# TensorE computes 27 products that nobody reads, in four waits of the head and the tail

## The chip, the core and the metric

The kernel runs on one core of one Trainium2 chip. The metric is the device time of one execution in microseconds (us), from three timed runs; a trace of one further execution, taken by the hardware profiler, shows where that time goes. TensorE (PE in the rows, with its weight loads as PEld) runs at one of two clocks that the chip grants it, 1.2 or 2.4 GHz; the profile gives the granted clock of a stretch as a share of the higher one, so 0.50 is 1.2 GHz and 1.00 is 2.4 GHz.

## The reference

Sixteen sequences of 512 tokens with 256 channels pass through four layers, each added to its input. What bears on the change, cut short:

```python
x = x + rwkv_block(layernorm(x))      # "mixing": keys, values, receptances, a scan over time, w_output,
                                      # then a channel mix with squared relu
x = x + experts(layernorm(x))         # 2 of 8 experts; only the first 1024 tokens (sequences 0 and 1) differ from bias
x = x + recurrence(layernorm(x))      # conv of 4 taps, two gates, h = a * h + b over time, W_out, rms norm
x = x + experts(layernorm(x))         # the same experts again

# inside rwkv_block, per sequence:
k, v, r = mix_k @ w_key, mix_v @ w_value, mix_r @ w_recept
x = x + (wkv(k, v) * sigmoid(r)) @ w_output
# inside recurrence, per sequence:
out = hs @ W_out.T ; out * rsqrt(mean(out * out) + eps) * gamma
```

## The kernel before, in words

The program is written by hand for five engines. Each engine has a list of steps, cut into turns -1 to 16, and works through its list strictly in that order; semaphores hold a step until its inputs are there. A turn takes one sequence through the mixing layer, one or two through the recurrence, and up to four tiles of 128 expert tokens. TensorE's list is the one that the change adds to. It has no free choice of order: whatever stands in front of a step has to be through first.

The PSUM has eight banks of 512 float32 columns. Banks 0 and 1 take transposes and row products (`bank_t`, `rows_t`), banks 2 to 4 are a ring for column products, banks 5 and 6 (`rows4`) collect the value products of the channel mix, bank 7 serves the experts. The first of those value products comes in turn 1, and the last reader of banks 5 and 6 is VectorE's `combine_last`, which signals `comb` "a" for sequence 15 in turn 16.

The first 60 us are one chain, since there is one sequence to work on at first. For sequence 0, TensorE transposes the normalised input (`transposes_in(0)`, line 2293), ScalarE evicts it, VectorE mixes neighbouring tokens (line 3335), TensorE makes keys, values and receptances (line 2298: 12 float32 products of 512 columns), VectorE scans over time (`weights_ahead`, lines 3416 and 3419, waits for TensorE's second key product; `surpluses`, `beta_sums` and so on follow), ScalarE makes the exponentials, VectorE writes the mixture (`gated`, line 3486), TensorE multiplies by w_output (`outputs(0)`, line 2311), VectorE adds the residual (`residual_mid`, line 3491) and normalises (line 3514), and TensorE transposes again (`transposes_mid(0)`). In between TensorE has `routing_spread()` and `transposes_in(1)` for sequence 1. After `transposes_mid(0)` come `keys(1)` (line 2304), and from there TensorE always has something to do.

The end is one chain again: sequence 15's recurrence. `gate_products(15)` (line 2304) make the gates, ScalarE and VectorE turn them into decays and inputs, VectorE scans (`recur(15)`, line 3569), TensorE multiplies by W_out (`rec_products(15)`, line 2311), ScalarE sums squares (line 1364), VectorE scales and adds (lines 3574, 3584, 3695). Beside it GpSimd gathers the experts' results (`picking(1, 0)` and `picking(1, 1)`, line 936) and VectorE adds them to sequences 0 and 1 (`merge(1, 0)` right behind `recur(15)`, `merge(1, 1)` at the very end, line 3673), from where they are stored.

A float32 product (`nc.tensor.matmul` on float32 operands) appears in the trace as two rows on PE and two weight loads; the 12 products of line 2298 are 24 rows.

`merge_bias(f, b)` (line 864) is a GpSimd DMA that adds the bias to the rows of sequence b before expert round f is merged into them. Both of round 1 wait for the same event, the experts' normalised rows, and count on the same semaphore, `biased`; `merge(1, 0)` waits for the count that the first of the two completes, `merge(1, 1)` for that of the second.

Of the kernel before, what the change touches and what calls it, by code (L numbers as in the profile page):

```python
# [11 lines left out]
B, T, D = 16, 512, 256  # L12
# [113 lines left out]
def last_rec(i):  # L126

    return sum(t <= i for t in REC_TURN) - 1
# [20 lines left out]
def hybrid_kernel(nc, x, vecs, bias_row, gamma_row, w_key, w_value, w_recept, w_output, f_w_key, f_w_recept,  # L149
                  f_w_value, w_r_t, w_i_t, w_out_t, expert_weights, expert_indices, w1, w2, out):  # L150
    ctx = ExitStack()
    with ctx:
        def sb(name, shape, dt=F32):
            return ctx.enter_context(nc.sbuf_tensor(name, shape, dt))

        def sem(name):
            return ctx.enter_context(nc.semaphore(name))

        def steps(name, names, runs):
            return Steps(sem(name), names, runs)  # L160
# [4 lines left out]
        ident = sb("ident", [P, P])  # L165
# [13 lines left out]
        fwr = sb("fwr", [P, DC, D])  # L179
# [68 lines left out]
        kvr_whole = space[:, DC * FF + 2 * DC * D:DC * FF + 5 * DC * D].rearrange("p (g c n) -> p g c n", g=3, c=DC)  # L248
# [47 lines left out]
        psum = ctx.enter_context(nc.psum_tensor("psum", [P, 8, T], F32))  # L296
# [18 lines left out]
        kvr_loaded = sem("kvr_loaded")  # L315
# [4 lines left out]
        weights_loaded = sem("weights_loaded")  # L320
# [55 lines left out]
        comb = steps("comb", ["a", "g"], B)  # L376
# [60 lines left out]
        def rows_of(b):  # L437
            return xf[:, TC * b:TC * (b + 1), :] if b < NB else rows_ring[:, (b - NB) % NX]
# [310 lines left out]
        def _(pool):  # L749
# [98 lines left out]
            def keep2(b):  # L848
                pool.wait_ge(zsum.sem, zsum.count(b, "z"))
                await_step(pool, plus_bias, b - NB, "b")  # L850
                pool.dma_start(rows_of(b).rearrange("p c d -> p (c d)"), z[:].rearrange("p c d -> p (c d)"), accum_op=ALU.add)\
                    .then_inc(plus_z.sem, 16)
# [7 lines left out]
            def merge_bias(f, b):  # L860
                pool.wait_ge(experts_hat.sem, experts_hat.count(f, f"h{NCH - 1}"))
                if (f, b) == (0, 0):
                    pool.wait_ge(bias_spread, TC * 16)
                pool.dma_start(rows_of(b).rearrange("p c d -> p (c d)"), bias_rows, accum_op=ALU.add).then_inc(biased.sem, 16)
# [28 lines left out]
            def mean_power(p):  # L893
                pool.wait_ge(fin.sem, fin.count(p, "ms"))
                power(rms[:], msq[:], fin_pow.sem)
# [18 lines left out]
            def norm_power(f):  # L914
                await_step(pool, lnf, f, "v0")
                pool.tensor_tensor(rstd[3][:, 0:NCH], varis[3][:, 0:NCH], half_neg[:, 0:NCH], ALU.pow).then_inc(experts_rstd, 1)
# [170 lines left out]
            def turn_11():  # L1087
                norm_power(1)
                keep2(10)
                keep1(11)  # L1090
                scaled_input(7)
                gather(NT)
                merge_bias(1, 1)
                norm1(12)
                mean_power(7)
                gather(NT + 1)
                norm3(8)
                residual(7)
                next_gather(11, 'b')
                next_gather(11, 'c')  # L1100
                keep2(11)
                norm3(9)
                norm2(11)
                scaled_input(8)
                mean_power(8)

            def turn_12():
                keep1(12)
                combine(10)
                keep3(8)  # L1110
                residual(8)
                next_gather(11, 'd')
                next_gather(12, 'b')
                norm1(13)
                norm3(10)
                keep3(10)
                merge_bias(1, 0)
                keep3(9)
                scaled_input(9)
                norm2(12)  # L1120
                next_gather(12, 'c')
                next_gather(12, 'd')
                mean_power(9)
                residual(9)
# [1162 lines left out]
        def _(pe):  # L2287
# [27 lines left out]
            def freed(consumer, run, name):  # L2315
                await_step(pe, consumer, run, name)

            def transposes_in(b):
                pe.wait_ge(hat1.sem, hat1.count(b, f"h{TC - 1}"))
                transposes(xhat[0], tr_in)  # L2320

            def transposes_mid(b):
                pe.wait_ge(hat2.sem, hat2.count(b, f"h{TC - 1}"))
                transposes(xhat[1], tr_mid)
# [11 lines left out]
            def keys(b):  # L2336
                if b == 0:
                    pe.wait_ge(kvr_loaded, 3 * 16)
                elif b == 1:
                    pe.wait_ge(kvr_split_lo, 1)  # L2340
                if b:
                    pe.wait_ge(key_lo.sem, key_lo.count(b - 1, "lo"))
                else:
                    pe.wait_ge(mix1.sem, mix1.count(b, "k1"))
                for c in range(DC):
                    await_step(pe, gates_out, last_rec(b - 1) - (last_rec(b - 1) in LATE), ("r1", "i0")[c])
                    await_step(pe, relu, b - 2, ("f5", "f6")[c])
                    columns_of(ring[f"k{c}"], b, 0, c, xk, key_parts)
# [71 lines left out]
            def rec_products(p):  # L2420
                pe.wait_ge(rec.sem, rec.count(p, "h1"))
                rows(rows_t, rec_sets[set_of(p)].hs, gwo, DC, rproj)
# [52 lines left out]
            def two_down(n):  # L2475
# [8 lines left out]
                        last.then_inc(half_down.sem, 1)  # L2484
                last.then_inc(tiles_done, 1)

            def routing_spread():
                pe.wait_ge(masks_made, 18)
                pe.wait_ge(route.sem, route.count(0, "idx"))
                for k in range(TOPK):  # L2490
                    nc.tensor.matmul(bank_e[:, 0:P], spread[k], choice_f[:, k, :], start=k == 0, stop=k == TOPK - 1)
                nc.tensor.matmul(bank_e[:, P:P + 1], experts_before, ones, start=True, stop=True).then_inc(route_pe.sem, 1)
# [23 lines left out]
            def turn_first():  # L2516
                freed(ev2, -2, 'e1')
                freed(fr_out, -2, 's')
                transposes_in(0)
                keys(0)  # L2520
                value_columns(0)
                recept_columns(0)

            def turn_0():
                routing_spread()
                freed(ev2, -1, 'e1')
                freed(fr_out, -1, 's')
                transposes_in(1)
                freed(ev1, 1, 'e1')
                outputs(0)  # L2530
                freed(zsum, 0, 'z')
                transposes_mid(0)
                keys(1)
                value_columns(1)
                recept_columns(1)
                freed(ev2, 0, 'e1')
                receptances(0)
# [674 lines left out]
            def turn_16():  # L3212
                channel_value(14, 7)
                tile_in(36)
                channel_key(15, 0)
                channel_key(15, 1)
                channel_key(15, 2)
                tile_up(36, 0)
                channel_key(15, 3)
                tile_up(36, 1)  # L3220
                channel_key(15, 4)
                tile_down(36)
                channel_value(15, 0)
                tile_in(37)
                freed(ev2, 15, 'e1')
                freed(fin, 13, f'f{TC - 1}')
                transposes_rec(14)
                tile_up(37, 0)
                channel_value(15, 1)
                tile_up(37, 1)  # L3230
                freed(ev3, 14, 'c1')
                receptances(15)
                tile_down(37)
                gate_products(14, [(relu, 15, f'f{j}') for j in (2, 3, 4)])
                tile_in(38)
                channel_value(15, 2)
                channel_value(15, 3)
                channel_key(15, 5, 14)
                channel_key(15, 6, 14)
                channel_key(15, 7, 14)  # L3240
                channel_value(15, 4)
                channel_value(15, 5)
                channel_value(15, 6)
                tile_up(38, 0)
                channel_value(15, 7)
                tile_up(38, 1)
                freed(fr_out, 15, 's')
                rec_products(14)
                tile_down(38)
                tile_in(39)  # L3250
                tile_up(39, 0)
                freed(fin, 14, f'f{TC - 1}')
                transposes_rec(15)
                tile_up(39, 1)
                tile_down(39)
                gate_products(15, [(relu, 15, f'f{j}') for j in (7, 5, 6)])
                freed(ev3, 15, 'c1')
                rec_products(15)

            turn_first()  # L3260
# [1113 lines left out]
```

## Time and profile before

| what | value |
|---|---|
| median of three runs | 1249.63 us (1249.07 to 1250.15) |
| the profiled execution, its time | 1251.48 us |
| the profiled execution, span from first to last instruction | 1249.6 us |
| mean granted TensorE clock | 0.977 |
| TensorE matmuls | 93% of the span |
| VectorE, ScalarE, GpSimd | 72%, 62%, 45% of the span |

A row of a timeline gives start, duration, engine, line, operation, out<-in and how many instructions were merged into it; in brackets stands how long the engine had been idle before, and what ended that. A row of the windows gives, for one stretch, the busy time of each engine, the granted clock as a mean over the stretch, the share of time in which the DMA engines were busy and their rate.

### The profile page before, as it was taken

The page shows a single profiled execution, that of the slowest core. Times are in us where ns is not written, and L with a number is a line of the kernel's source. Part 1 is how long each engine was busy: PE and PEld are TensorE (multiplying, and loading weights), DVE is VectorE, ACT ScalarE, POOL GpSimd, SP SyncE. Part 2 cuts the span into 40 slices and gives each one's busy share as a digit, 9 for nine tenths or more (in the row PEclk, how much of TensorE's full clock was granted, in tenths as well). Part 3 has the DMA queues.
Part 4 walks back from the last instruction along what each step waited for, and adds up shares of the span by engine and source line. Part 5 has one row for each costly group of instructions (what it writes and reads, how often), then busy time and mean ns, then how long its engine had stood idle before and what let it go on. Part 6 is the DMA issues. An engine that isn't in the chain of part 4 may idle for free. (4 is left out here: it accounts for less than half of the span.)

```text
span 1249.6 us, 17613 instructions
## 1 busy us (share of the span) xinstructions
PE 1164.1 (93%) x5992; PEld 962.9 (77%) x5992; DVE 901.8 (72%) x1539; ACT 778.0 (62%) x1170; POOL 567.9 (45%) x533
## 2 busy tenths in 40 slices
PE   5399999999999999999988998999999999999982
PEld 2278888888787878878877877878878878788871
DVE  7899987668745776775989887779767836474344
ACT  3565664666645757566567877567677646583633
POOL 6256733535253152652687626528263632334024
PEclk9699999999999999999999998999999999999996
DMA  8002256736667485566342134677555675745643
GB/s 224 17 18 51 35 171 170 208 105 170 191 168 221 128 200 171 162 178 191 92 98 61 34 82 113 188 203 200 141 142 162 181 201 167 193 154 148 182 147 114
DMA packets 115624, 180.64 MB, mean 145 GB/s; under 512 B 10312, under 2 KB 86736, under 8 KB 115536
## 3 DMA queue, kind: packets, MB, share of 16 engines
q1 hardware_dynamic: 94720, 124.46, 30.7%
q0 software_dynamic: 15056, 49.83, 20.6%
q10 hardware_dynamic: 5760, 5.25, 1.2%
q8 instruction: 48, 0.79, 0.3%
q14 instruction: 40, 0.33, 0.1%
HBM read 140.16 MB, written 16.27 MB: 125 GB/s over the span
## 5 line engine op out<-in xcount | busy, mean ns | idle before, releaser
L2400 PE MATMUL psum<-fwv,hid 128*128 128x256 f32 x1024 | 238.9, 382 | 0.1
L2400 PEld LDWEIGHTS psum<-fwv,hid 128*128 128x128 f32 x1024 | 191.6, 191 | 29.1 <-issue 2.7
L803 POOL TENSOR_TENSOR rstd<-varis,half_neg 128x4 f32<-128x4 f32 x64 | 93.0, 1453 | 248.6 <-DVE varis L3322 197.2
L2441 PEld LDWEIGHTS psum<-xst,ew 128*128 128x128 f32 x1024 | 123.3, 192 | 6.4 <-ACT xst L1371 1.6
L2441 PE MATMUL psum<-xst,ew 128*128 128x128 f32 x1024 | 125.4, 276 | 1.2 <-ACT xst L1371 0.6
L2449 PE MATMUL psum<-ew,hidt 128*128 128x256 f32 x512 | 116.3, 380 | 1.6 <-ACT hidt L1384 1.3
L807 POOL TENSOR_SCALAR xhat<-rows_ring,negmean,rstd 128x256 f32<-128x256 f32 x104 | 104.4, 1013 | 15.0 <-PE psum L2293 8.7
L2449 PEld LDWEIGHTS psum<-ew,hidt 128*128 128x128 f32 x512 | 96.3, 190 | 16.2 <-ACT hidt L1384 2.5
L1384 ACT ACTIVATE hidt<-psum 128x512 f32<-128x512 f32 x80 | 47.8, 597 | 96.0 <-PE psum L2441 84.8
L927 POOL DMA_INDIRECT xs<-xf_rows,token_of_slot x40 | 50.9, 1272 | 118.2 <-PE psum L2429 103.1
L1286 ACT ACTIVATE hid<-psum 128x512 f32<-128x512 f32 x128 | 74.8, 593 | 47.0 <-PE psum L2304 33.9
L2304 PE MATMUL psum<-halves,kw_hi 128*128 128x512 f32 x360 | 102.9, 408 | 0.4 <-ACT timely L1259 0.3
L2304 PE MATMUL psum<-xfk_hi,fwk_hi 128*128 128x512 f32 x256 | 90.2, 434 | 6.2 <-ACT hid L1286 6.0
L3541 DVE SCALAR_TENSOR_TENSOR space<-space,vec 128x512 f32<-128x512 f32 x90 | 63.2, 771 | 35.4 <-ACT space L1307 35.4
L2304 PE MATMUL psum<-xfk_hi,fwk_lo 128*128 128x512 f32 x256 | 81.4, 399 | 0.0
L2304 PE MATMUL psum<-parts,fwk_hi 128*128 128x512 f32 x256 | 80.8, 397 | 0.0
L1290 ACT ACTIVATE hid<-hid 128x512 f32<-128x512 f32 x128 | 77.6, 627 | 3.0 <-ACT ys L1392 2.0
L2304 PEld LDWEIGHTS psum<-halves,kw_hi 128*128 128x128 f32 x360 | 67.0, 190 | 16.1 <-issue 0.8
L2293 PE MATMUL psum<-ident,xhat 128*128 128x128 f32 x360 | 48.8, 280 | 28.6 <-DVE xhat L3514 19.8
L2304 PE MATMUL psum<-parts,gw_hi 128*128 128x512 f32 x256 | 70.8, 398 | 3.5 <-DVE parts L3343 2.2
L2311 PE MATMUL psum<-gwo,space 128*128 128x256 f32 x240 | 57.4, 394 | 17.2 <-DVE space L3569 17.2
L2311 PE MATMUL psum<-wo,dec 128*128 128x256 f32 x256 | 60.8, 392 | 9.3 <-DVE dec L3486 9.1
(340 smaller groups left out, 2581.9 us busy)
## 6 DMA issues: line engine op xcount, KB each, us to landing
ew<-in_w SPq DMA_DIRECT2D x64, 1024.0 KB, 6.0
ew<-in_w SPq DMA_DIRECT2D x64, 512.0 KB, 5.1
rows_ring<-bias_rows POOLq DMA_DIRECT2D x28, 512.0 KB, 5.7
rows_ring<-in_x SPq DMA_DIRECT2D x14, 512.0 KB, 6.4
rows_ring<-y POOLq DMA_DIRECT2D x14, 512.0 KB, 5.5
out<-rows_ring SPq DMA_DIRECT2D x14, 512.0 KB, 6.7
rows_ring<-sf POOLq DMA_DIRECT2D x13, 512.0 KB, 4.6
rows_ring<-space POOLq DMA_DIRECT2D x12, 512.0 KB, 5.1
```

Source lines behind the costliest of these rows:

```text
L803: pool.tensor_tensor(dst, src, half_neg[:, 0:src.shape[1]], ALU.pow).then_inc(done, 1)
L807: pool.tensor_scalar(dst[:, c, :], src[:, c, :], negmean[n][:, c:c + 1], rstd[n][:, col0 + c:col0 + c + 1], ALU.add, ALU.mult).then_inc(st ...
L927: pool.indirect_dma_start(out=xs[n % 2][:], out_offset=None, in_=xf_rows, in_offset=bass.IndirectOffsetOnAxis(ap=token_of_slot[:, t:t + 1] ...
L1286: nc.scalar.activation(hid[:, j % NHID, :], ring[f"f{j}"], ACT.Relu).then_inc(relu.sem, 1)
L1290: nc.scalar.activation(hid[:, j % NHID, :], hid[:, j % NHID, :], ACT.Square).then_inc(sq.sem, 1)
L2293: last = nc.tensor.transpose(bank_t[:, c, k * P:(k + 1) * P], src[:, k, c * P:(c + 1) * P], ident[:])
L2304: last = nc.tensor.matmul(dst, w[a][:, c, m * P:(m + 1) * P], src[b][:, c, :], start=n == 0, stop=n == len(terms) - 1)
L2311: last = nc.tensor.matmul(dst[:, k, :], src[:, c, k * P:(k + 1) * P], w[:, c, :], start=c == 0, stop=c == chunks - 1)
L2400: last = nc.tensor.matmul(rows4[:, k, :], hid[:, j % NHID, k * P:(k + 1) * P], fwv[:, j, :], start=j == 0 and k % 2 == 0, stop=j == FC - 1 ...
L2441: last = nc.tensor.matmul(bank_e[:, j * P:(j + 1) * P], ew1[:, c, at:at + P], xst[:, c, :], start=c == 0, stop=c == DC - 1)
L2449: last = nc.tensor.matmul(bank_e[:, 0:D], hidt[:, j, :], ew2[:, j, :], start=j == 0, stop=j == FC - 1)
L3541: nc.vector.scalar_tensor_tensor(s.cv[:, c, :], s.xc[:, c, j:j + T], col(f"conv{j}", c), s.cv[:, c, :], ALU.mult, ALU.add).then_inc(conv.s ...
```

## The change

`unread_products(count, moving)` issues `count` float32 products of 512 columns with the identity as stationary operand, into bank 6, and nobody reads them. They stand at four places of TensorE's list: 2 behind `transposes_in(0)`, 7 behind `transposes_in(1)`, 7 between the wait for `residual_mid` of sequence 0 and `transposes_mid(0)`, and 11 between `gate_products(15)` and `rec_products(15)`. Each group waits once, for the data that it reads (the weights' loads) or, at the end, for the last reader of bank 6. The two `merge_bias` calls of round 1 change places, so that the bias of sequence 0 is added first.

```diff
@@ GpSimd, turn 11 and turn 12
                 gather(NT)
-                merge_bias(1, 1)
+                merge_bias(1, 0)
                 norm1(12)
...
                 keep3(10)
-                merge_bias(1, 0)
+                merge_bias(1, 1)
                 keep3(9)
@@ TensorE
+            def unread_products(count, moving):
+                for _ in range(count):
+                    nc.tensor.matmul(psum[:, 6, :], ident[:], moving.rearrange("p c n -> p (c n)"), start=True, stop=True)
+
+            def early_products(count):
+                pe.wait_ge(kvr_loaded, 3 * 16)
+                unread_products(count, kvr_whole[:, 0])
+
+            def idle_products(count):
+                pe.wait_ge(weights_loaded, 6 * 16)
+                unread_products(count, fwr[:])
+
+            def late_products(count):
+                pe.wait_ge(comb.sem, comb.count(B - 1, "a"))
+                unread_products(count, fwr[:])
+
@@ TensorE, turn_first and turn_0
                 transposes_in(0)
+                early_products(2)
                 keys(0)
...
                 transposes_in(1)
+                idle_products(7)
                 freed(ev1, 1, 'e1')
                 outputs(0)
                 freed(zsum, 0, 'z')
+                idle_products(7)
                 transposes_mid(0)
                 keys(1)
@@ TensorE, turn 16
                 gate_products(15, [(relu, 15, f'f{j}') for j in (7, 5, 6)])
                 freed(ev3, 15, 'c1')
+                late_products(11)
                 rec_products(15)
```

TensorE's list from the first transposes on, before (`space` holds the loaded key weights, `timely` the mixed inputs, `wo` is w_output, `halves` are the mixed inputs of sequence 1):

```order
L2293 MATMUL psum<-ident,xhat 128x128 x8
L2298 MATMUL psum<-timely,space 128x512 x12
L2491 MATMUL psum<-ew 128x128 x2
L2492 MATMUL psum<-ew 128x1
L2293 MATMUL psum<-ident,xhat 128x128 x8
L2311 MATMUL psum<-wo,dec 128x256 x8
L2293 MATMUL psum<-ident,xhat 128x128 x8
L2304 MATMUL psum<-halves,kw_hi 128x512 x4
```

The same place now:

```order
L2293 MATMUL psum<-ident,xhat 128x128 x8
L2489 MATMUL psum<-space,ident 128x512 x2
L2298 MATMUL psum<-timely,space 128x512 x12
L2507 MATMUL psum<-ew 128x128 x2
L2508 MATMUL psum<-ew 128x1
L2293 MATMUL psum<-ident,xhat 128x128 x8
L2489 MATMUL psum<-fwr,ident 128x512 x7
L2311 MATMUL psum<-wo,dec 128x256 x8
L2489 MATMUL psum<-fwr,ident 128x512 x7
L2293 MATMUL psum<-ident,xhat 128x128 x8
L2304 MATMUL psum<-halves,kw_hi 128x512 x4
```

Nothing is moved; three groups of line 2489 stand in front of the keys of sequence 0, of its output products and of its second transposes, so each of these now has to wait until its group is through.

TensorE's list at the end of the program, before (`parts` are the halves of the convolved input, `gwo` is W_out):

```order
L2304 MATMUL psum<-parts,gw_hi 128x512 x4
L2304 MATMUL psum<-parts,gw_lo 128x512 x2
L2304 MATMUL psum<-parts,gw_hi 128x512 x4
L2304 MATMUL psum<-parts,gw_lo 128x512 x2
L2311 MATMUL psum<-gwo,space 128x256 x8
```

And now:

```order
L2304 MATMUL psum<-parts,gw_hi 128x512 x4
L2304 MATMUL psum<-parts,gw_lo 128x512 x2
L2304 MATMUL psum<-parts,gw_hi 128x512 x4
L2304 MATMUL psum<-parts,gw_lo 128x512 x2
L2489 MATMUL psum<-fwr,ident 128x512 x11
L2311 MATMUL psum<-gwo,space 128x256 x8
```

The fourth group stands between the last gate products and the last products by W_out. On VectorE, ScalarE and SyncE nothing changes, and on GpSimd only which sequence's rows the two bias DMAs add to.

## Rows read from the trace of the kernel before

**Rows 1.** The page: busy time of each engine over the whole span.
```profile
PE 1164.1 (93%) x5992; PEld 962.9 (77%) x5992; DVE 901.8 (72%) x1539; ACT 778.0 (62%) x1170; POOL 567.9 (45%) x533
```

**Rows 2.** PE's waits, 62 to 600 us: waiter <- releaser: total us, times, longest.
```profile
PE psum L2293 <- POOL xhat L807: 1.9, 3, 1.2
...
PE psum L2441 <- ACT xst L1371: 0.2, 1, 0.2
```

**Rows 3.** Timeline of PE, 0 to 75 us.
```profile
10.35 1.94 PE L2293 MATMUL psum<-ident,xhat 128*128 128x128 f32 x8 [10.35 <-DVE xhat L3514]
16.70 12.77 PE L2298 MATMUL psum<-timely,space 128*128 128x512 f32 x24 [4.41 <-DVE timely L3335]
...
33.30 1.09 PE L2293 MATMUL psum<-ident,xhat 128*128 128x128 f32 x8 [2.88 <-POOL xhat L807]
43.24 6.29 PE L2311 MATMUL psum<-wo,dec 128*128 128x256 f32 x16 [8.85 <-DVE dec L3486]
58.96 1.94 PE L2293 MATMUL psum<-ident,xhat 128*128 128x128 f32 x8 [9.43 <-DVE xhat L3514]
...
69.85 3.69 PE L2311 MATMUL psum<-fwr,xhat 128*128 128x256 f32 x16
```

**Rows 4.** Windows: busy us of PE, PEld, DVE, ACT, POOL; granted clock; DMA share, GB/s.
```profile
34.90:43.20 8.30, 0.00 (x0) 0.00 (x0) 8.13 (x8) 6.43 (x7) 0.00 (x0) 0.50 0.00 0
43.24:48.50 5.26, 5.26 (x13) 4.18 (x14) 3.92 (x5) 1.15 (x2) 0.00 (x0) 0.50 0.00 0
49.57:58.90 9.33, 0.00 (x0) 0.00 (x0) 8.25 (x19) 2.63 (x2) 4.07 (x2) 0.63 0.00 0
58.96:62.10 3.14, 3.14 (x12) 2.86 (x13) 3.14 (x3) 1.16 (x2) 0.00 (x0) 0.50 0.87 166
...
758.50:765.30 6.80, 5.67 (x13) 4.52 (x14) 6.22 (x13) 6.74 (x9) 6.03 (x5) 0.50 0.95 215
1211.90:1219.70 7.80, 5.77 (x25) 4.42 (x24) 1.92 (x2) 2.46 (x5) 3.03 (x3) 1.00 0.40 132
1222.70:1231.30 8.60, 0.00 (x0) 0.00 (x0) 5.47 (x6) 4.03 (x5) 6.77 (x7) 0.50 0.32 91
```

**Rows 5.** Timeline of PE's weight loads within the products of line 2298.
```profile
19.39 0.34 PEld L2298 LDWEIGHTS psum<-timely,space 128*128 128x128 f32 x1 [0.52 <-issue]
20.25 0.34 PEld L2298 LDWEIGHTS psum<-timely,space 128*128 128x128 f32 x1 [0.52 <-issue]
...
22.44 0.19 PEld L2298 LDWEIGHTS psum<-timely,space 128*128 128x128 f32 x1 [0.24 <-issue]
22.87 0.19 PEld L2298 LDWEIGHTS psum<-timely,space 128*128 128x128 f32 x1 [0.24 <-issue]
```

**Rows 6.** Timeline of VectorE, 0 to 80 us.
```profile
22.65 1.22 DVE L3419 TENSOR_TENSOR_SCAN timely<-decay,timely 128x512 f32<-128x512 f32 x1 [1.12 <-issue]
...
44.57 2.74 DVE L3335 SCALAR_TENSOR_TENSOR timely<-dec,vec,xn 128x512 f32<-128x512 f32 x4
49.57 1.23 DVE L3491 TENSOR_TENSOR y<-psum,y 128x1024 f32<-128x1024 f32 x1 [2.26 <-PE psum L2311]
...
64.36 1.33 DVE L3419 TENSOR_TENSOR_SCAN timely<-decay,timely 128x512 f32<-128x512 f32 x1 [0.71 <-ACT timely L1254]
...
68.16 1.54 DVE L3335 SCALAR_TENSOR_TENSOR xhat<-dec,vec,xn 128x512 f32<-128x512 f32 x2
```

**Rows 7.** Timeline of all engines, 1196 to 1250 us.
```profile
1231.15 3.76 DVE L3673 SCALAR_TENSOR_TENSOR xf<-ew,choice_w,xf 128x256 f32<-128x256 f32 x8
...
1231.38 6.14 PE L2311 MATMUL psum<-gwo,space 128*128 128x256 f32 x16 [11.72 <-DVE space L3569]
...
1236.36 0.95 POOL L936 DMA_INDIRECT ew<-ys_rows,slot_i  x1 [0.30 <-issue]
...
1243.10 3.75 DVE L3673 SCALAR_TENSOR_TENSOR xf<-ew,choice_w,xf 128x256 f32<-128x256 f32 x8
```

**Rows 8.** DMA issues, 1215 to 1250 us: issues, median us to landing.
```profile
ew<-ys_rows,slot_i POOLq DMA_INDIRECT x16, 2.8
```

## The prediction, made before the changed kernel was run

> **What bounds the kernel now.** First the page's busy times: TensorE computes in 93% of the span, the next engine in 72% [rows 1]. Then TensorE's waits: from 62 to 600 us there are five kinds, from 1.9 us in total down to 0.2 [rows 2]. So in the long middle TensorE's own work sets the pace, and what it starts earlier it should finish earlier. The exceptions are the first 60 us and the last 30, which I read next, in TensorE's timeline. It stands idle for 8.85 us before the output products, for 9.43 us before the second transposes [rows 3] and for 11.72 us before the last products by W_out [rows 7]. The windows show the clock: 0.50 while it stands idle at 34.90 to 43.20, and still 0.50 for 5.26 us after it resumes at 43.24; 0.50 again for 3.14 us after 58.96; 0.50 before 1231.38 [rows 4]. Every chain step on TensorE there runs slowly. Eight row products take 6.29 us at 43.24 and 6.14 us at 1231.38, against 3.69 us at 69.85, where the clock is up; eight transposes take 1.94 against 1.09 [rows 3, 7]. The same is to be seen within line 2298: weight loads 0.86 us apart at 20 us and 0.43 apart at 22 us [rows 5]. Idle time itself costs nothing there; the clock after it does.
>
> **The price of one unread product.** It has the shape of those of line 2298, two rows each: 2 x 0.43 = 0.86 us at the full clock, 2 x 0.86 = 1.71 us at half [rows 5].
>
> **The early two.** They start behind the transposes, at 12.29, and need at most 3.42 us, so they end by 15.7, a microsecond before the keys' input is there at 16.70 [rows 3]. They cost nothing and have TensorE at work from 10.35. Rises came 5.26 us and 3.14 us after work began [rows 4], and about 4.4 us after 16.70 (16.70 to some 21.1, between the paces of [rows 5]); so by 15.6 at the latest the clock is up and the keys start fast. The second key product, the eighth row, then ends some 2.4 us earlier. VectorE had waited 1.12 us for it before its first scan at 22.65 [rows 6]; I credit 1.12 us and no more, because VectorE's own earlier work ends at 21.53. From there to 43.24 VectorE and ScalarE hand on to each other, so the mixture is ready at 42.12. Bounds: 0 (clock not up) to 1.12.
>
> **The first seven.** They follow the transposes at 33.30, which wait for GpSimd and not for TensorE [rows 3]. The keys now end 2 us earlier, so TensorE idles longer before 33.30, and I take it to be at half clock: transposes until 35.24, then the products. With a rise 3.14 to 5.26 us after 33.30 (36.4 to 38.6), 0.7 to 2.0 products are slow and 6.3 to 5.0 fast: they end at 41.8 to 42.9, in the middle 42.4. The output products are held up by 0.2 us there (0.8 at worst), but take 3.69 instead of 6.29 us and end at 46.1 instead of 49.53. The residual on VectorE needs them and VectorE: its work before ends at 44.57 + 2.74 = 47.31 [rows 6], now 46.19. So the residual starts at 46.2 instead of 49.57, at most 3.4 us earlier; with no credit from the early two, VectorE's 47.31 binds and it is 2.3. I take 3.2, near the upper end, since both the products and VectorE's work point to 46.2.
>
> A row first: after 58.96 the clock was up at 62.1, 3.14 us after the transposes had begun and only some 1.6 us after the keys had, while rises with no transposes ahead took 4.4 and 5.26 us [rows 3, 4]. So transposes count as work for the clock here. The Trainium skill, TensorE: Matmul & The Clock Gate, Part 4 (PE-mode transpose), says the opposite: a transpose does not engage the full clock, since it is not counted as busy in the same way. By that rule the first seven's rise would be reckoned from 35.24, the products would end at 42.8 to 43.9 and the residual would come 2.6 us earlier, not 3.2.
>
> **The second seven.** They start when the residual has read its banks, at 46.2 + 1.23 = 47.4, run at full clock until 53.5, and the transposes are due at 58.96 - 3.2 = 55.8: hidden. The transposes then take 1.09 instead of 1.94 us, and the keys of sequence 1 start fast. VectorE's scan at 64.36 waited 0.71 us for them and follows an evicted transpose; with both faster its own queue binds, and it gains about 0.9 us more (bounds 0 and 1.7, the latter TensorE's own gain). TensorE's next products, at 69.85, follow VectorE's row that ends at 69.70 [rows 3, 6], so VectorE's shift counts there: 3.2 + 0.9 = **4.1 us**. From there TensorE is the bound [rows 2], and the shift stays.
>
> **The last eleven.** The gate products end at 1219.65 with the clock up [rows 4]. Eleven times 0.86 us ends at 1229.1, 2.2 us before the scan releases TensorE at 1231.38: no delay. The products by W_out take 3.69 instead of 6.14 us: **2.45 us** (bounds 0 and 2.45). Behind them wait ScalarE and then VectorE; VectorE's `merge(1, 0)` ends at 1231.15 + 3.76 = 1234.9, as the products now do, and two microseconds of ScalarE lie in between. Late next could be the gathers for `merge(1, 1)`: the last is issued at 1236.36 and lands 2.8 us later, at 1239.2 [rows 7, 8], against 1243.10 - 2.45 = 1240.65: covered by 1.5 us.
>
> **The rest.** Each group waits for loads that ended long before (weights) or for a reader that is done before the gates; nothing is queued behind on other engines. The exchanged bias DMAs are the same size, wait for the same event, and their sums are first read in the last 20 us: 0, covered by hundreds of microseconds.
>
> **The sum.** 4.1 + 2.45 = 6.55 us. The profiled execution took 1251.48 us (span 1249.6); it would take 1244.9. That execution was 1.85 us above the median of the three runs, 1249.63, which becomes **1243.1 us**. About 0.2%, 2.5 us, is what a measurement can tell from no change, so the bound lies at 1247.1.
>
> **Rivals.**
> *The clock falls again in the gaps that the products leave*, 2.2 us before the second transposes and 2.2 us before the last products. For: after 2.88 us of idling and 1.09 us of transposes it had fallen by 34.90 [rows 3, 4]; after 49.57 it fell within about 2.4 us (0.63 as a mean of 9.33 us [rows 4]). Against: 2.03 us without work between 1211.90 and 1219.70 did not bring it down, 1.00 throughout [rows 4]; 2.2 is nearer to that. Then the last products are slow for some 3.2 us, losing 1.6, and the 0.9 of the second transposes goes: 4.05 us are left, 1245.6. Beside this, the Trainium skill, same page, Part 1, says that the gate runs freely and does not start anew with the kernel, so the fast part begins elsewhere from run to run; the three delays here, 3.14 to 5.26 us, agree, while the runs' spread of 1.1 us shows little of it.
>
> *The head's gain is swallowed.* If VectorE, GpSimd or a load turns out late by the same 4 us somewhere behind 62 us, TensorE waits there, and the tail alone is left: 1247.2, no change that can be told. For: the handover at 69.70 is tight. Against: 3.6 us of waits in 540 us, and every other engine's work follows from TensorE's.
>
> *The transposes do not count* (the rule above; the 3.14 us row speaks against it): 0.6 us less, 1243.7.
>
> *The products do not raise or hold the clock, so they only stand in the way* (slower). Place: the first seven. From 35.24 they would need 12.0 us at half clock, to 47.2, 4.0 us past 43.24; the second seven from 54.8 to 66.8, 3.8 us past the transposes; the last eleven at half clock from where it fell, 1222.7, end at 1235.5, 4.1 us past 1231.38. Sum +11.9 us: 1261.5. It decides from where the first seven end after 45.5. For: the identity as operand, as in transposes. Against: those did raise the clock, and so did line 2298's products of the same shape.
>
> **Chances.** Forecast 0.62, gaps 0.19, swallowed 0.10, transposes 0.05, slower 0.04. Faster by over 0.2%: 0.62 + 0.19 + 0.05 = 0.86; within 0.2%: 0.10; slower: 0.04. Range: up to 1247.2, which takes in gaps and swallowed; down to 1241.0, because the clock also falls in the middle, for 6.8 us at 758.5 [rows 4], up to 3.4 us of slowness that a shifted program may or may not meet; I allow 2 of them.
>
> **What would show it.** Right: granted clock 1.00 during the output products, the second transposes and the last products; 3.7 us for each of the two row products, 1.1 for the transposes; first scan at 21.5; TensorE's row of line 2311 from 69.85 now near 65.8. Wrong: the products of line 2489 ending after VectorE's mixture by more than a microsecond, 0.50 in the last products, or new waits on TensorE between 62 and 600 us that add up to some 4 us.

## The result, and the profile after

| | changed kernel | before |
|---|---|---|
| median, 17 runs each | 1248.24 us (1246.00 to 1252.48) | 1250.85 us (1249.07 to 1254.83) |
| profiled execution, its span, mean clock | 1247.27, 1245.4 us, 0.989 | 1251.48, 1249.6 us, 0.977 |

The ratio is 0.9974, with an interval from 0.9964 to 0.9984: 3.3 us faster (2.0 to 4.5). Forecast were 6.55 us, and 1248.24 lies above the range, which ended at 1247.2. Of the 5.1 us up to it from the forecast 1243.1, 1.2 are the base (1250.85 over seventeen runs, where the first three gave 1249.63); the rest is missing gain, about half of what was forecast. The page shows TensorE's added work, 21 us of it:

```profile
PE 1185.0 (95%) x6046; PEld 971.1 (78%) x6046; DVE 901.8 (72%) x1539; ACT 778.4 (63%) x1170; POOL 570.3 (46%) x533
```

The head came out much as forecast. TensorE's timeline of the changed kernel, 0 to 75 us:

```profile
9.77 1.94 PE L2293 MATMUL psum<-ident,xhat 128*128 128x128 f32 x8 [9.77 <-DVE xhat L3534]
16.25 12.23 PE L2298 MATMUL psum<-timely,space 128*128 128x512 f32 x24 [2.07 <-DVE timely L3355]
...
32.30 1.09 PE L2293 MATMUL psum<-ident,xhat 128*128 128x128 f32 x8 [2.87 <-POOL xhat L807]
...
42.25 3.69 PE L2311 MATMUL psum<-wo,dec 128*128 128x256 f32 x16 [1.15 <-DVE dec L3506]
...
55.52 1.10 PE L2293 MATMUL psum<-ident,xhat 128*128 128x128 f32 x8 [1.74 <-DVE xhat L3534]
...
65.33 3.69 PE L2311 MATMUL psum<-fwr,xhat 128*128 128x256 f32 x16
```

The output products take 3.69 us instead of 6.29, the second transposes 1.10 instead of 1.94, and the row that stood at 69.85 starts at 65.33, 4.52 us earlier [rows 3]. But 0.58 us of that was there at the first transposes (9.77 against 10.35), ahead of every added product, so the groups are worth some 3.9 us in this pair of profiles (4.1 forecast). VectorE's rows that answer to [rows 6], of the same execution:

```profile
21.66 1.22 DVE L3439 TENSOR_TENSOR_SCAN timely<-decay,timely 128x512 f32<-128x512 f32 x1 [0.59 <-issue]
...
46.23 1.22 DVE L3511 TENSOR_TENSOR y<-psum,y 128x1024 f32<-128x1024 f32 x1
...
59.94 1.22 DVE L3439 TENSOR_TENSOR_SCAN timely<-decay,timely 128x512 f32<-128x512 f32 x1
```

The last products came as forecast too. TensorE, 1204 to 1236 us; the last row answers to the 6.14 us of [rows 7]:

```profile
1210.57 1.58 PE L2304 MATMUL psum<-parts,gw_hi 128*128 128x512 f32 x4 [1.98 <-DVE parts L3363]
...
1217.78 9.60 PE L2489 MATMUL psum<-fwr,ident 128*128 128x512 f32 x22
1229.58 3.72 PE L2311 MATMUL psum<-gwo,space 128*128 128x256 f32 x16 [2.20 <-DVE space L3589]
```

But the first of these rows stands later by only 3.35 us in the trace of before, with the same wait, so TensorE comes to the tail 3.35 us earlier and not 4.5:

```profile
1213.92 1.19 PE L2304 MATMUL psum<-parts,gw_hi 128*128 128x512 f32 x4 [1.98 <-DVE parts L3343]
```

The windows of the changed kernel (columns as in [rows 4]) show where it now runs at half clock:

```profile
16.50:19.90 3.40, 3.40 (x5) 1.36 (x5) 3.40 (x8) 0.11 (x1) 0.00 (x0) 0.50 0.98 299
...
42.25:45.94 3.69, 3.69 (x16) 2.94 (x16) 3.56 (x5) 0.00 (x0) 0.00 (x0) 1.00 0.00 0
...
630.90:634.30 3.40, 3.11 (x12) 2.36 (x11) 2.92 (x4) 1.34 (x3) 2.69 (x3) 0.50 0.25 77
753.80:760.60 6.80, 5.90 (x14) 4.72 (x15) 6.10 (x13) 6.74 (x9) 6.03 (x5) 0.50 1.05 259
1211.20:1214.60 3.40, 3.40 (x10) 2.64 (x9) 0.00 (x0) 0.69 (x1) 2.28 (x3) 0.50 0.13 39
1217.78:1233.30 15.52, 13.32 (x39) 6.96 (x37) 8.92 (x13) 7.02 (x8) 11.97 (x12) 1.00 0.33 95
```

The gate products, at full clock before [rows 4], run for 3.4 us at half. So the loss lies between 600 and 1218 us, where the change puts nothing.

Set row against row, the lead over the trace of before is 4.5 us at 65 us and still 4.8 at 850. Then (in the times of before) 0.86 us of it goes at 879, where TensorE waits 3.12 us for GpSimd's normalised rows instead of 2.26, 1.0 at 899, where it now waits for ScalarE, and 1.6 in the gate products; the last products bring 2.4 again, and the spans differ by 4.2 us. The 0.86 is not the change's: e3 below, which adds no product, waits 3.12 us there as well.

### The profile page after: what moved, and what is told of

The parts are those of the page before. It is cut to its first block and busy times, and to the rows that moved or that the text cites. A ratio compares the mean times of both kernels' runs of the same rounds, so it can differ in the third digit from the quotient of the medians.

```text
span 1245.4 us, 17721 instructions
## 1 busy us (share of the span) xinstructions
PE 1185.0 (95%) x6046; PEld 971.1 (78%) x6046; DVE 901.8 (72%) x1539; ACT 778.4 (63%) x1170; POOL 570.3 (46%) x533
## 5 line engine op out<-in xcount | busy, mean ns | idle before, releaser
L3398 DVE TENSOR_TENSOR halves<-timely,halves 128x1024 fp32r<-128x1024 f32 x45 | 55.6, 1256 | 17.4 <-ACT halves L1244 12.8
L3355 DVE SCALAR_TENSOR_TENSOR timely<-dec,vec,xn 128x512 f32<-128x512 f32 x96 | 66.9, 754 | 1.7
```

What stands on the lines that cost most here:

```text
L3355: nc.vector.scalar_tensor_tensor(dst[:, c, :], diff[:, c, :], col(m, c), xn[:, c, 0:T], ALU.mult, ALU.add).then_inc(st.sem, 1)
L3398: nc.vector.tensor_tensor(parts[1], whole, parts[0].bitcast(F32), ALU.subtract).then_inc(lo.sem, 1)
```

## The experiments

All experiments add products that nobody reads, or leave some of the added ones out; every kernel computes the whole reference.

### The parts of the change

The head alone, the tail alone (with the exchanged DMAs), the exchange alone, and the changed kernel once more:

```diff
e1_head, e16_head_again (from the changed kernel)
-                late_products(11)
e2_tail (from the changed kernel)
-                early_products(2)
-                idle_products(7)
-                idle_products(7)
e3_swap (from the kernel before)
-                merge_bias(1, 1)
+                merge_bias(1, 0)
...
-                merge_bias(1, 0)
+                merge_bias(1, 1)
```

> The first three groups (2, 7, 7 products) and the exchanged bias DMAs, without the last eleven. Theory A (the groups do what the rows show, 4 us in the head; what differs between executions is where else the clock falls): 3 to 4 us under the kernel before, ratio 0.997, and in the profile the row products of line 2311 after w_output at 3.7 us, the ones at the end at 6.1 us. Theory B (the middle swallows the head's shift, where TensorE waits for GpSimd at 850 to 900 us): under 1.5 us, ratio over 0.9988, with a shift of 4 us at 65 us and under 1.5 us at 1190 us. Theory C (the tail's gain is what is missing): 3 to 4 us, as much as the whole change.

> The last eleven products and the exchanged bias DMAs alone. Theory A: on average somewhat under 2.4 us, since the clock falls in the gap before the last products in some executions; ratio 0.998 to 0.9985. Theory B: the full 2.4 us, ratio 0.998. Theory C: under 1 us, ratio over 0.9992, with the last products slow in the profile or the gain lost behind them.

> The exchanged bias DMAs alone, no unread product. All theories: no difference, ratio 0.999 to 1.001; its profile is a second one of what is in effect the kernel before. Theory A: the places and lengths of the stretches at half clock between 600 and 800 us and in the last 50 us differ from those of the kernel before's profile. Theory B: they stand at the same steps, and so does every wait of TensorE.

> The changed kernel once more. Theory A: the profile shows other stretches at half clock than the first profile of it (gate products of sequence 15 fast, or the last products slow, or another fall in the head), and its span differs from 1245.4 us by more than 1 us or the times spread over 4 us as before; ratio 0.996 to 0.9985. Theory B: the same stretches, and again 1.5 us of shift lost between 850 and 900 us.

| kernel | median us (runs) | before, beside it | ratio and interval |
|---|---|---|---|
| e1_head | 1251.10 (11) | 1251.81 | 0.9995 [0.9983, 1.0007] |
| e2_tail | 1249.37 (11) | 1251.81 | 0.9986 [0.9972, 0.9999] |
| e3_swap | 1251.24 (12) | 1251.81 | 0.9999 [0.9983, 1.0014] |
| e4_again | 1248.68 (12) | 1251.81 | 0.9977 [0.9967, 0.9987] |

The exchange is worth nothing and the tail 1.8 us (0.1 to 3.5; 2.45 were forecast). The head is what failed: 0.6 us instead of 4.1, though its profile too has the early start (65.36 us).

### Filling more waits

My first theory was that the head's gain is given back by falls of the clock at later waits. So I filled the wait before the gate products (e5, and e6 without the last eleven), four waits in the middle, at some 630, 670, 715 and 753 us (e7, from the kernel before), and all of them (e8; e11 again; e10 with 13 last products; e12 without the gates' two; e9 without the head's groups).

```diff
+            def between_products(count):
+                pe.wait_ge(y_out, NT)
+                for _ in range(count):
+                    nc.tensor.matmul(bank_e, ident[:], fwr[:].rearrange("p c n -> p (c n)"), start=True, stop=True)
...
+                between_products(2)
...
+                between_products(2)
...
+                between_products(1)
...
+                between_products(3)
...
+                late_products(2)
                 gate_products(15, [(relu, 15, f'f{j}') for j in (7, 5, 6)])
```

> The changed kernel with two more unread products ahead of the gate products of sequence 15, in the 1.98 us in which TensorE waits for VectorE there. Theory G (the head's shift of 4 us carries the program to where the clock falls in that wait, as in three of three profiles with the head's groups and in none of three without, so that the gate products lose 1.3 us): gate products at full clock, 5.8 us instead of 7.2, and about 1.3 us under the changed kernel, ratio to the kernel before 0.9965. Theory B (the shift is lost to waits for GpSimd and VectorE between 600 and 900 us): no more than the changed kernel, ratio 0.9975 or above.

> The head's groups without the last eleven, with the same two products ahead of the gate products. Against e1_head's 0.9995: theory G 0.9985, theory B 0.9995. Their difference is the price of the fall at the gates; what is then still missing of the 4 us was lost before 1200 us.

> The kernel before with eight unread products in four waits of TensorE between 620 and 760 us (2, 2, 1 and 3, into the experts' PSUM bank, which is free there), none in the head and the tail. Theory D (about 10 us at half clock between 620 and 880 us cost TensorE time that nobody else covers): no stretch at half clock left from 620 to 770 us and 1 to 3 us under the kernel before, ratio 0.998 to 0.999. If other engines set the pace there: clock at full, ratio 0.9995 to 1.0005; slower by over 1 us if the products stand in the way.

> The changed kernel with both additions. Theories G and D: ratio 0.995 to 0.996, no stretch at half clock between 60 us and the last products, and a smaller spread between executions than the 6 us of the kernel before. Theory B: 0.997 to 0.998.

> e8_all without the head's three groups (2, 7, 7). Theory F (the head's 4 us are real and are given back at later waits by slow stretches, so they show in full where those waits are filled): 3 to 4 us over e8_all, ratio to the kernel before about 0.996. Theory B (the middle's waits swallow the head's shift in any case): within 1 us of e8_all, ratio 0.993 to 0.994.

> e8_all with 13 instead of 11 products ahead of the last products by W_out: 0.7 us of wait are left there instead of 2.4, so the clock should not fall in it, as it did in one profile (e5_gates). Theory F: 0 to 1 us under e8_all, ratio 0.9925 to 0.9935, last products at 3.7 us; if the two more stand in the way, up to 1 us over it.

> e8_all once more: ratio 0.9925 to 0.9945 and 8 us under the kernel before; the profile with or without a slow stretch at 874 to 900 us, where TensorE waits 2.3 to 3.1 us for GpSimd and which none of the products fills.

> The changed kernel with the eight products of the middle, without the two ahead of the gate products. Theory F: between the changed kernel and e8_all, and 0.5 to 1.5 us over e8_all by the fall at the gates where it happens; ratio 0.993 to 0.9955. If the middle's products alone make the difference: as e8_all.

| kernel | groups | median us (runs) | before, beside it | ratio and interval |
|---|---|---|---|---|
| e5_gates | change, gates | 1249.08 (12) | 1251.99 | 0.9977 [0.9962, 0.9991] |
| e6_head_gates | head, gates | 1249.16 (12) | 1251.99 | 0.9982 [0.9969, 0.9995] |
| e7_middle | middle | 1250.87 (12) | 1251.99 | 0.9994 [0.9980, 1.0009] |
| e8_all | change, gates, middle | 1243.30 (6) | 1251.99 | 0.9932 [0.9907, 0.9957] |
| e9_no_head | tail, gates, middle | 1252.10 (12) | 1252.57 | 0.9999 [0.9988, 1.0011] |
| e10_thirteen | as e8, 13 at the end | 1243.92 (6) | 1252.57 | 0.9926 [0.9911, 0.9941] |
| e11_all_again | as e8 | 1243.81 (6) | 1252.57 | 0.9930 [0.9915, 0.9945] |
| e12_no_gates | change, middle | 1244.16 (6) | 1252.57 | 0.9929 [0.9915, 0.9944] |

With everything filled the kernel is 8.5 to 9.3 us faster than before; these are the best versions, and the gates' two and the thirteen add nothing that can be told. But the pieces don't add up. In e5 the gates ran at full clock and the time stayed that of the change: the clock fell at the last products instead. The middle alone gave nothing, and without the head (e9) neither. Their traces show why. TensorE's row of the last expert tile (line 2449) in e9:

```profile
1207.48 5.28 PE L2449 MATMUL psum<-ew,hidt 128*128 128x256 f32 x16 [4.45 <-DMA ew<-in_w]
```

The tile's weights are late, by 4.45 us here and 4.64 in e7, where TensorE waits 1.13 us in the kernel before; the clock then falls (0.50 from 1207.3 to 1210.7 in e9), and the lead of 4 to 6 us that they had behind 765 is gone. The load was issued when it always is, 0.4 us ahead of the tile's first transposes. The DMA view of e9, 1196.9 to 1207.6 us (queues: packets, MB, share; then issues: number, KB, us to landing):

```profile
q8 instruction: 1, 0.02, 0.5%
...
ew<-in_w SPq DMA_DIRECT2D x1, 1024.0 KB, 10.4
```

### Moving the fetch without moving the work

So the next kernels add instructions that were meant to take next to no time: float32 products of one column, in the wait behind the first transposes. Sixteen (as many as the head's) are added to e9 and e7, behind a wait for the same loads, and eight to the head alone and to the change; the head alone runs once more.

```diff
+            def short_products(count):
+                for _ in range(count):
+                    nc.tensor.matmul(psum[:, 6, 0:1], ident[:], kvr_whole[:, 0, 0, 0:1], start=True, stop=True)
...
                 transposes_in(0)
                 early_products(2)
+                short_products(8)
```

> The kernel without the head's groups (gates, middle and the last products filled), plus 16 float32 products of one column, behind the first transposes, where TensorE waits anyway; the product that they make is read by nobody. They add as many TensorE instructions as the head's 16 products do, and no time to speak of. Theory C (the last tile's weights were late because TensorE's instruction fetch, 16 KB on queue q8, fell 5.1 to 5.3 us behind the load's issue, where the load's last parts land; the fetch follows TensorE's count of instructions): the fetch moves to some 6 to 8 us ahead of the load, the load lands after 6 to 7 us, the wait of 4.45 us goes and with it the half clock behind it; the last turn comes some 5 us earlier, ratio 0.995 to 0.997. Rival H (the head's warm products keep the load on time in some other way, or the stores and the bias beside it decide): the wait of 4.5 us stays, ratio 0.999 to 1.001.

> The kernel before with the middle's eight products and the same 16 products of one column. Theory C: the last tile's weights land in time, the 4.0 us that the middle had gained at 765 reach the end in part (falls of the clock at 875 and at the last products stay), ratio 0.996 to 0.998. Rival H: the wait of 4.6 us and the ratio of 0.9994 stay.

> The head's groups alone, plus 8 products of one column behind the first. Theory B (what the head gains is given back as half clock at later waits, above all at 875 and at the gate products): ratio as the head alone, 0.999 to 1.0005. Rival C2 (the head alone gained nothing because its instructions move a fetch onto a transfer that matters in most executions): another count moves the fetch again, ratio 0.996 to 0.9975.

> The head's groups alone, once more on this chip, for one more profile. Theory B: ratio 0.999 to 1.0005, the shift at 62 is 4 to 4.5 us and what is left at the end goes with the time at half clock behind 600, some 0.45 us for each us of it. Rival C2: a wait for a transfer of over 2 us stands in the profile, where the head's shift goes.

> The changed kernel plus 8 products of one column behind its first group. Theory B (the head's gain of 4 us is there in every execution and is given back by falls of the clock that come and go from one execution to the next; instruction counts do nothing): as the changed kernel, ratio 0.9965 to 0.9985. Rival C2 (the count of TensorE's instructions ahead of the later waits decides; with 8 more the head keeps its 4 us, as in the one run of the head with 8 short ones): the head's 3.6 us and the last products' 2.5 us add up, ratio 0.9945 to 0.996.

> The head's groups with the 8 short products, once more. Theory B: the 0.9971 of the first run was in part chance, the ratio comes between it and the head's own two (0.9995 and 0.9983), 0.9975 to 0.999. Rival C2: 0.9965 to 0.9977 again.

| kernel | median us (runs) | before, beside it | ratio and interval |
|---|---|---|---|
| e13_no_head_16_short | 1249.45 (12) | 1251.91 | 0.9976 [0.9962, 0.9990] |
| e14_middle_16_short | 1251.85 (12) | 1251.91 | 0.9995 [0.9983, 1.0007] |
| e15_head_8_short | 1247.63 (12) | 1251.91 | 0.9971 [0.9957, 0.9984] |
| e16_head_again | 1249.97 (12) | 1251.91 | 0.9983 [0.9970, 0.9995] |
| e17_change_8_short | 1245.46 (6) | 1251.77 | 0.9949 [0.9934, 0.9963] |
| e18_head_8_short_again | 1247.78 (10) | 1251.77 | 0.9971 [0.9958, 0.9984] |

With eight products more that compute one column each, the changed kernel is 6.4 us faster than the kernel before (4.6 to 8.3), where 6.55 were forecast and 3.3 came, and the head alone 3.6 us, twice, where it had given 0.6 and 2.1. (The intervals of the change and of e17 do not overlap; those of e15 and e16 do.) The eight gain nothing in the head itself, though the clock stays up through the keys in e15 and e17: TensorE's row of line 2311 starts at 65.23, 66.11 and 67.12 us in e15, e17 and e18, and at 65.33 to 66.92 in the change, e1, e4 and e16, without them.

In e13 and e14 the late load is gone, as the fetch theory says. The same row of e13:

```profile
1209.90 3.72 PE L2449 MATMUL psum<-ew,hidt 128*128 128x256 f32 x16 [1.13 <-ACT hidt L1384]
```

Their times moved less than expected: e13 by 2.9 us against e9, and e14 not at all against e7 (its profiled span is 2.9 us shorter than e7's, which the medians don't confirm). Two reasons can be seen. The sixteen are not free: in both kernels they run for 6.83 us and keep the keys waiting, which start 8.4 us behind the first transposes instead of 6.35 in e9 and e7. In e13:

```profile
11.90 6.83 PE L2493 MATMUL psum<-space,ident 128*128 128x1 f32 x32
18.58 13.16 PE L2298 MATMUL psum<-timely,space 128*128 128x512 f32 x24
```

And with sixteen more, the fetch falls on another transfer, at 620 us, as it does in the changed kernel. There GpSimd's DMA `rows_ring<-sf` (line 857) holds up ScalarE (line 1295), and ScalarE TensorE. The DMA view of the changed kernel, 619 to 625.5 us, and ScalarE's row:

```profile
q8 instruction: 1, 0.02, 1.0%
...
rows_ring<-sf POOLq DMA_DIRECT2D x1, 512.0 KB, 5.7
```

```profile
624.81 1.02 ACT L1295 ACTIVATE sf<-psum 128x1024 f32<-128x1024 f32 x1 [2.65 <-DMA rows_ring<-sf]
```

The same place of e17, DMA from 620.6 to 626 us (no row of q8 there) and ScalarE:

```profile
q0 software_dynamic: 200, 0.66, 60.2%
...
rows_ring<-sf POOLq DMA_DIRECT2D x1, 512.0 KB, 4.7
```

```profile
625.38 1.02 ACT L1295 ACTIVATE sf<-psum 128x1024 f32<-128x1024 f32 x1 [1.62 <-DMA rows_ring<-sf]
```

TensorE, whose next row waits for ScalarE, in the changed kernel and then in e17:

```profile
629.83 0.73 PE L2304 MATMUL psum<-xfk_hi,fwk_hi 128*128 128x512 f32 x2 [2.23 <-ACT hid L1286]
```

```profile
630.40 0.73 PE L2304 MATMUL psum<-xfk_hi,fwk_hi 128*128 128x512 f32 x2 [1.21 <-ACT hid L1286]
```

A microsecond of TensorE's wait hangs on the fetch: 2.2 to 2.9 us in the six traces that have it there and nothing added in this wait (the change, e1, e4, e5, e6, e16), 1.21 to 1.25 in five without it (e2, e3, e15, e17, e18). The sixth without it is the kernel before, and it waited as long:

```profile
634.80 0.73 PE L2304 MATMUL psum<-xfk_hi,fwk_hi 128*128 128x512 f32 x2 [2.51 <-ACT hid L1286]
```

Its transfer landed in time, after 4.7 us, but GpSimd issued it later, at 624.99, 1.17 us behind ScalarE's row of line 1286, where in e3 it was 0.08 us ahead of it. So against this one trace the change lost nothing here; against e2 and e3 it lost 1.0 us. In e17 the clock does not fall behind the wait (0.50 in the changed kernel); but it does not fall in e4, e5, e6 and e16 either, so the fall isn't shown to be the fetch's:

```profile
630.90:634.30 3.40, 2.35 (x16) 1.77 (x15) 3.05 (x4) 1.88 (x4) 3.23 (x3) 1.00 0.00 0
```

The next place is `rows_ring<-space` (line 901) at 890 us. The head alone (e16), the DMA view from 892.3 us and TensorE:

```profile
q8 instruction: 1, 0.02, 0.9%
...
rows_ring<-space POOLq DMA_DIRECT2D x1, 512.0 KB, 6.2
```

```profile
899.31 1.20 PE L2304 MATMUL psum<-parts,gw_hi 128*128 128x512 f32 x4 [0.87 <-ACT space L1327]
```

With eight short products (e15) the packet is gone from there, and so is TensorE's wait:

```profile
rows_ring<-space POOLq DMA_DIRECT2D x1, 512.0 KB, 4.8
```

```profile
894.82 1.07 PE L2304 MATMUL psum<-parts,gw_hi 128*128 128x512 f32 x4
```

Read over all twenty traces, the three places sort without an exception: the transfer is late where the packet on q8 comes 1.6 to 5.3 us behind its issue, and in time where the packet comes ahead of the issue, 6.2 us or more behind it, or not at all.

| transfer | late: packet behind the issue, landing | in time: packet, landing |
|---|---|---|
| `rows_ring<-sf`, 620 us | 1.6 to 3.2 us, 5.6 to 6.5 us: change, e1, e4 to e6, e8, e10 to e14, e16 | 2.0 us ahead or none near, 4.6 to 4.7 us: before, e2, e3, e7, e9, e15, e17, e18 |
| `rows_ring<-space`, 890 us | 1.8 to 4.2 us, 5.7 to 6.4 us: change, e1, e4 to e6, e16 | 0.9 us ahead or more, or over 7 us behind, 4.8 us: the others |
| last weights, 1198 us | 5.1 and 5.3 us, 10.4 and 10.6 us: e9, e7 | 6 us ahead or more, or 6.2 to 6.5 us behind, 6.4 to 7.0 us: the others |

So my first theory is replaced by this one: the head's products do their work in the head, and by their number they move a fetch onto two transfers behind 600 us. That the number of TensorE's instructions takes about half of the gain away is shown by the eight short products; that it does so through these two transfers is shown for the waits at 630 and 899, and open for the rest.

## Why the prediction was wrong

**What held.** An unread product cost 9.60 / 11 = 0.87 us at full clock (0.86 forecast). The first scan started at 21.66 (forecast 21.5), the output products at 42.25 (42.4), VectorE's residual at 46.23 (46.2), the second transposes at 55.52 (55.8), the row of line 2311 at 65.33 (65.8). The row products took 3.69 and 3.72 us (3.69). In this profile no group stood in the way, and the exchanged DMAs cost nothing (e3, 0.9999). The head was worth 3.6 us with the fetch out of the way (4.1 forecast) and the tail 1.8 (2.45).

**Two reasons were only half right.** The early two had the clock up at about 13.1, as forecast (their rows start 0.85 and 0.80 us apart, and 0.43 from 13.15 on), but behind the wait of 2.07 us before the keys it fell again, to 0.50 from 16.5 to 19.9. The scan came 0.99 us earlier, of 1.12 credited, but 0.58 of this is the earlier first transposes; the early two are worth 0.4 here. And the transposes at 32.30 ran at full clock (1.09 us), where I had taken half; with that the first seven were through 1.15 us before the output products could start, instead of 0.2 us late. So the output products started at VectorE's mixture and not, as reckoned, at the end of the products, and 42.25 against 42.4 is in part luck. In e4, the same kernel, it went the other way: the clock stayed up in the keys, the scan came at 21.12, the transposes at 33.53 were slow (1.97 us), and the first seven did stand in the way; the output products started only at 43.05, 1.5 us behind the mixture, and the residual waited 0.91 us for them.

**The step that failed** is "From there TensorE is the bound [rows 2], and the shift stays". I read TensorE's waits only up to 600 us. Behind that, at 630 and at 899, TensorE waits for ScalarE, and ScalarE for transfers, and the 32 rows and 32 weight loads that the head's groups add to TensorE's program moved its fetches onto both. Against the same kernel with eight short products (e17) that cost 1.0 us of waiting at 630 (2.23 against 1.21) and 0.74 at 899 (0.4 to 1.1 in the six traces with the fetch there, none in the others). That is some 1.8 of the 3.1 us between the two (0.9974 against 0.9949). Up to 600 us the step held: the lead was 4.7 us there.

The rest goes with the clock, as far as the profiles tell. Mean clock and span give the time at half clock, (1 - 0.989) x 2 x 1245.4 = 27 us in the profile of the change, (1 - 0.993) x 2 x 1241.2 = 17 in that of e17, where it does not fall at 630, at 753 or at the gates, but does at 872. At the gates alone, 24 rows took 7.4 us instead of 5.74, 1.6 us more. That a later lead brings these falls about was not shown: e18, with eight short products, fell at 753 again, and the gates fell in the profiles of the change, e1 and e4, but not in that of e16, which is the kernel of e1.

**The rivals.** "The head's gain is swallowed" came nearest with 1247.2 and a tenth of the chance; its place was right (behind 62 us), its cause, a late engine or load, half right; that the time comes so near is luck, since the head kept part of its gain and the tail gave 1.8 us and not 2.45. "The clock falls again in the gaps" happened mostly in other gaps than those I named: the 2.2 us before the last products did not bring it down here (1.00 from 1217.78 to 1233.30), while in e5 and e12 2.40 us at the same place did, and in e11 2.41 did not. In the other gap it happened in e10, e16 and e18: 1.75 us before the second transposes, these still fast, and 0.50 from some 57.2 us on, in the keys behind them. Whether transposes count for the clock could not be told from these runs: in the head of the change the clock fell in the products behind them, so that no rise begins with transposes alone.

**What stays open.** What decides in which waits the clock falls, from one execution to the next. Why e14's median did not gain, beyond the two reasons above. How one packet holds up a load by 4 us. And all-filled with the fetch off the transfer at 620 us, where e8 still has it (ScalarE's wait is 3.16 us), was not tried.

## What to carry to other kernels

A gain at the head of a long program is only as safe as every later wait of the engine: read the waits to the end, and the transfers behind them, before carrying a shift through. When an edit adds or removes instructions on an engine, compare where that engine's instruction fetches now fall against the transfers that others wait for; a few short instructions in an idle wait can move them, if the wait is longer than they are (here eight took 1.8 to 2.1 us, sixteen 6.8). And judge a part of a change with that position held still, or two placements of it: here one and the same part was worth 0.6 to 2.1 us or 3.6.

## What the runs showed of the hardware

With a fetch of 16 KB 1.6 to 4.2 us behind its issue, a transfer of 512 KB landed after 5.6 to 6.5 us instead of 4.6 to 4.8; with one 5.1 to 5.3 us behind, a load of 1 MB landed after 10.4 and 10.6 us instead of 6.4 to 7.0. The Trainium skill, Runtime: NRT & Kernel Launch, Instruction fetch mechanics, says that an engine's instructions are streamed in blocks of 16 KiB over a queue of their own and that the cost of crossing a block is mostly hidden. The traces agree on the block (49 packets with 0.80 MB on q8 in the change). That section says nothing of other transfers, and there the cost was not hidden: where the block met a transfer that others wait for, TensorE waited 0.4 to 1.6 us longer for one of 512 KB and 3.3 to 3.5 us longer for the last weights. Here the measurement decides.

Half-clock stretches came and went behind one and the same wait: 3.45 us before line 2304 at 753 us in the change and in e17 alike, with 6.8 us at 0.50 from 753.8 on in the one, and 1.00 throughout in the other.
